# Unread products at waits of the matrix engine, and one weight rounding moved on the vector engine

### Which function is being tuned?

```python
def attn(x, w_qkv, w_out, q_gamma, k_gamma):      # NH = 16 heads, HD = 32
    q, k, v = split(x @ w_qkv)                    # 512 x 1536
    q = rope(rmsnorm(q, q_gamma)); k = rope(rmsnorm(k, k_gamma))
    s = where(causal, q @ k.T / sqrt(HD), -1e30)
    return (softmax(s) @ v) @ w_out

def ffn(x, weight):                               # 512 x 512
    # both operands: per block of 128, scaled by max|.|/448, rounded to fp8 e4m3, scaled back
    return quant_dequant(x) @ quant_dequant(weight).T

x = x + attn(layernorm(x), ...)
x = x + ffn(layernorm(x), weight)
```

### What does the change do?

A new helper `keep_warm` issues n products of 128 x 128 by 128 x 512 into a PSUM bank; nobody reads their result, and the next real product in that bank overwrites it. It is called in `first_steps` (20 products), in `late_steps` (11), in `last_step` (27) and in `body` for the first step of each of the batches 1 to 3 (2 each). Where `first_steps` had loops over `scores(0, 0, u)`, the same calls stand in the same order, with the products between them. On DVE `wffn_round(0)` moves from ahead of `row_max(0, 0, 0)` to behind the fourth unit of `row_max(1, 1, u)`.

```diff
+            def keep_warm(bank, n):
+                for _ in range(n):
+                    pe.matmul(bank[:], wqkv_hi[:, 0, 0:P], wqkv_hi[:, 0, 0:N], start=True, stop=True,
+                              skip_group_check=True)
 # late_steps
-                for u in range(3):
-                    scores(s, 2, u)
+                scores(s, 2, 0)
+                scores(s, 2, 1)
+                keep_warm(slot[0], 3)
+                scores(s, 2, 2)
                 transpose_qk(s + 1)
-                for u in range(3, 6):
-                    scores(s, 2, u)
+                keep_warm(slot[0], 4)
+                scores(s, 2, 3)
+                keep_warm(slot[0], 1)
+                scores(s, 2, 4)
+                keep_warm(slot[0], 3)
+                scores(s, 2, 5)
 # last_step
                 late_transpose(2)
+                keep_warm(tp[0], 6)
                 last_out(3, (3,))
+                keep_warm(tp[0], 3)
                 late_ffn(2)
                 for w in range(3, len(LATE)):
                     late_transpose(w)
+                    keep_warm(tp[0], 6)
                     late_ffn(w)
 # first_steps, PE
+                keep_warm(sp_[1], 5)
                 transpose_qk(1)
...
                 project(3, 3, 1, [2])
-                for u in range(4, 6):
+                keep_warm(pv, 3)
+                scores(0, 0, 4)
+                keep_warm(pv, 1)
+                scores(0, 0, 5)
+                project(3, 3, 1, [3])
+                scores(0, 0, 6)
+                keep_warm(pv, 1)
+                for u in range(7, 10):
                     scores(0, 0, u)
-                project(3, 3, 1, [3])
-                for u in range(6, 11):
-                    scores(0, 0, u)
+                    keep_warm(pv, 2)
+                scores(0, 0, 10)
+                keep_warm(pv, 4)
                 transpose_max(0, 0)
 # body
                         if k == 2:
+                            if hg == 0:
+                                pe.wait_ge(s_mneg, s + 1)
+                                keep_warm(sp_[0], 2)
                             attend(s, hg, range(0, 4), 4, True, False, (False,))
 # first_steps, DVE
                 rotated(1)
-                wffn_round(0)
                 row_max(0, 0, 0)
                 qk_lo(1)
...
                 ln_shift(1)
-                for u in range(NS):
+                for u in range(0, 4):
+                    row_max(1, 1, u)
+                wffn_round(0)
+                for u in range(4, NS):
                     row_max(1, 1, u)
```

### Where does the old version spend its time?

How to read it: one execution, slowest core, us unless ns; L and a number is a source line. 1 busy time by engine, 2 the same in 40 slices (tenths; PEclk the granted TensorE clock), 3 DMA queues, 4 the chain that set the end, 5 groups by cost and what they waited for, 6 DMA issues and landing times.

```text
span 522.2 us, 8990 instructions
## 1 busy us (share of the span) xinstructions
PE 469.8 (90%) x3210; PEld 347.8 (67%) x3210; DVE 397.9 (76%) x1029; ACT 223.7 (43%) x477; POOL 279.7 (54%) x197
## 2 busy tenths in 40 slices
PE   1996898999899999898998999898999987899866
PEld 1996585849485877566685867566686854458744
DVE  5899649786889867878784766878764788775882
ACT  2732255554534436253433536253433336154540
POOL 5376704682928383683918283684927268231362
PEclk9999559999999999999998999999999999899998
DMA  8716103442345130403372130403352040602002
GB/s 249 247 47 155 42 0 93 135 98 53 91 130 135 41 82 12 99 15 91 125 216 55 38 85 11 97 17 95 111 146 57 13 101 10 163 21 103 1 0 80
DMA packets 31900, 43.88 MB, mean 84 GB/s; under 512 B 7408, under 2 KB 12400, under 8 KB 31856
## 3 DMA queue, kind: packets, MB, share of 16 engines
q1 hardware_dynamic: 26048, 36.36, 26.0%
q10 hardware_dynamic: 5808, 6.95, 4.7%
HBM read 13.80 MB, written 4.19 MB: 34 GB/s over the span
## 4 chain that ended last, share of the span: by engine, by line
PE 59%; DVE 24%; issue 5%; POOL 4%; ACT 4%; ACTq 2%; DMA 2%; SPq 0%; POOLq 0%; DVEq 0%
PE sp L509 6%; PE tp L533 6%; DVE sp L1280 6%; PE pv L553 5%; PE gp L479 5%; PE dn L553 5%; PE gp L480 5%; PE gp L481 5%; PE tp L528 3%; ACTq L346 2%; PE tp L494 2%; DVE qkT_lo L1269 2%; PE sp L425 2%; ACT prob L968 2%; PE sp L427 2%
## 5 line engine op out<-in xcount | busy, mean ns | idle before, releaser
L1280 DVE CUSTOM_DVE_ANT_0 sp<-sp,mask_q 128x128 f32<-128x128 f32 (+3 forms) x256 | 121.4, 511 | 50.3 <-PE sp L509 48.5
L968 ACT ACTIVATE prob<-tp 128x512 f32<-128x512 f32 x150 | 83.4, 601 | 75.2 <-PE tp L533 72.9
L479 PE MATMUL gp<-wqkv_hi,hT_hi 128*128 128x384 f32 x248 | 88.9, 359 | 2.9 <-DVE hT_lo L1248 1.4
L509 PE MATMUL sp<-k_stack,q_stack 96*128 96x128 f32 (+3 forms) x256 | 78.9, 366 | 11.5 <-DVE rowmax L1280 11.3
L1684 POOL TENSOR_TENSOR ss<-ss,half_neg 128x32 f32<-128x32 f32 (+1 forms) x17 | 87.9, 5171 | 2.0 <-DVE ss L1521 1.7
L480 PE MATMUL gp<-wqkv_lo,hT_hi 128*128 128x384 f32 x248 | 84.8, 342 | 0.0
L481 PE MATMUL gp<-wqkv_hi,hT_lo 128*128 128x384 f32 x248 | 84.5, 341 | 0.0
L1693 POOL TENSOR_TENSOR rot<-qk,rope_c 128x512 f32<-128x512 f32 x30 | 39.0, 1320 | 72.7 <-ACT qk L943 68.8
L533 PE MATMUL tp<-q_stack,k_stack 97*128 97x384 f32 (+2 forms) x240 | 71.2, 377 | 0.0
L509 PEld LDWEIGHTS sp<-k_stack,q_stack 96*128 96x128 f32 x256 | 46.0, 200 | 27.5 <-DVE rowmax L1280 25.4
L943 ACT COPY qk<-gp 128x256 f32<-128x256 f32 x62 | 23.3, 375 | 83.3 <-PE gp L481 81.3
(11 more groups left out here) (245 smaller groups left out, 868.9 us busy)
## 6 DMA issues: line engine op xcount, KB each, us to landing
q_stack<-qkT_hi SPq DMA_DIRECT2D x128, 64.0 KB, 2.0
k_stack<-qkT_hi SPq DMA_DIRECT2D x100, 64.0 KB, 2.0
q_stack<-qkT_lo SPq DMA_DIRECT2D x64, 64.0 KB, 2.0
out<-x SPq DMA_DIRECT2D x16, 256.0 KB, 2.2
k_stack<-qkT_lo SPq DMA_DIRECT2D x48, 64.0 KB, 2.0
x<-in_L_attn_x SPq DMA_DIRECT2D x3, 1024.0 KB, 5.6
xh<-in_L_attn_x ACTq DMA_DIRECT2D x2, 1024.0 KB, 5.8
k_stack<-qkT_hi ACTq DMA_DIRECT2D x28, 64.0 KB, 2.1
```

The costliest lines, as they stand in the source:

```text
L479: pe.matmul(dst, a_hi[:, i, :], w_hi[:, i], start=(i == 0), stop=False)
L509: mm = pe.matmul(bank[:, lo:lo + width], q_st[:, j, t * P:(t + 1) * P], k_st[:, j, 0:width], start=(i == 0), stop=True, skip_group_check=True)
L968: act.activation(prob[:, v, :], tp[v % 2][:], ACT.Exp, scale=SM_SCALE).then_inc(s_exp, 1)
L1280: ins = dve.tensor_tensor_reduce(out=src, in0=src, in1=mask_q[:, N - w:N], scale=1.0, scalar=NEG, op0=ALU.add, op1=ALU.max, accum_out=m[:, ...
```

### How long did it take before?

| | before |
|---|---|
| time, median of 3 runs | 521.17 us |
| the profiled execution's own time | 523.99 us |
| its span in the trace | 522.2 us |
| PE busy | 469.8 us (90%) |
| DVE busy | 397.9 us (76%) |
| POOL busy | 279.7 us (54%) |
| ACT busy | 223.7 us (43%) |
| share of PE in the chain that ended last | 59% |
| share of DVE in that chain | 24% |
| mean granted clock of PE | 0.967 |

### Did it help?

New time over old: 0.9915, so faster.

| | before | after |
|---|---|---|
| time, median of 9 runs | 521.17 us (518.58 to 523.14) | 517.23 us (514.48 to 518.49) |
| ratio, after to before | | 0.9915, 95% interval 0.9888 to 0.9943 |
| the profiled execution's own time | 523.99 us | 517.23 us |
| its span | 522.2 us | 515.4 us |
| mean granted clock of PE | 0.967 | 0.993 |

The account below looks back on a forecast made before the run. PE at half its clock was taken to set the pace where the change acts first. Sum: 521.2 - 8.5 (first steps) - 1.5 (end) - 0.2 = 511 us, with a range of 506 to 517 us.

Parts of the forecast that it names:

- That PE runs at half its clock after its short waits, and that products in the waits prevent it: From 52 to 78 us: clock 0.53 and 0.55 after microsecond idles between score units; products filling the waits keep it up.
- That the first steps gain about 8.5 us, with the rounding falling where DVE idled 5.23 us: 52 to 78 us: about 5.9 us from 65 us on, 1.5 us before, about 1 us from the moved rounding.
- That the rounding is shorter where POOL is idle: Rounding's new place on DVE: shorter than now, as POOL is idle there; its first sum took 2.28 us before.
- That the move is a gain at all: First row maxima: moving the rounding away frees DVE about 1 us earlier; it lands where DVE idled 5.23 us.
- The end: End of the kernel: gains about 1.5 us, products going from 0.43 to 0.24 us, less what six products overrun.
- The late steps: Late steps: they hang on transfers issued by ACT, so the gain is only 0 to 0.5 us.
- The dip near 280 us, and the six products in `body`: Dip near 280 us gives 1.3 us; six products in `body`, at 0.24 us, cost 1.4 us.
- The rival: Clock falls nevertheless, a quarter to a third of 15 to 27 us of products exposed: about 526 us; chance slower 0.04.

### Why the prediction missed: the wait that was to hide the rounding lay ahead of its new place

The kernel gained 4.4 us (ratio 0.9915; 517.23 us), where 10 us and a time of 511 us were predicted. The main cause: the unread products on PE, the matrix engine, keep its clock at 2.4 GHz and are worth 8.5 us by themselves (ratio 0.9836, 512.6 us, with the products added and the rounding left in its old place), but moving the weight rounding on DVE, the vector engine, in between the row maxima of step 1 takes about half of it back. In the trace of the whole change PE waits 2.05 us for the row maximum behind the rounding, at 65.8 us, and then its granted clock is 0.53 for the 7 us to 74 us.

- **That PE runs at half its clock after its short waits, and that products in the waits prevent it.** Right. The clock of the first stretch went from 0.53 to 1.00; with the products alone it is 1.00 over the whole execution. The Trainium skill, "TensorE: Matmul & The Clock Gate", section "A second HAM failure mode: psum-queue depth-cycling", describes short idle times between groups of products that make the clock swing between its levels. The trace agrees: before the change, PE's waits behind 49 us were 1.00 and 1.10 us long, and the clock fell near 53 us.
- **That the first steps gain about 8.5 us, with the rounding falling where DVE idled 5.23 us.** This is the step that failed. The wait of 5.23 us stood ahead of the third unit of row maxima, and the rounding was moved behind the fourth. The trace of before shows it: the row with the wait is of a unit 256 columns wide, and the units behind the new place are 384 columns wide and more. Besides, the wait was measured with PE at half clock; at full clock it is 2.62 us. In its new place the rounding takes 2.6 us, PE runs out of scores that it can make with two banks, and waits 2.05 us. Measured gain in the traces, from the start to step 1's maxima: 2.7 us, against 7.1 us with the products alone. With the products alone the whole kernel lies inside the predicted range.
- **That the rounding is shorter where POOL is idle.** Right in itself: 0.69 us for each of its three sums instead of 2.28 and 1.83 us for the worst two. It did not help, as the old place cost little: with the rounding gone from there DVE stood idle for 4.63 us until PE's first scores came, and it reached step 0's maxima only 0.65 us earlier (5.85 against 6.50 us behind the start of its sum of the rotated parts), where 1 us was predicted.
- **That the move is a gain at all.** Moved alone it changed nothing (ratio 1.0009, 0.9981 to 1.0037). With the products and the rounding placed behind the second unit of row maxima instead of the fourth, PE's wait shrank to 0.70 us, the clock held in the trace, and the kernel took 514.3 us, still longer than the 512.6 us with the rounding in its old place.
- **The price of the wait.** From step 0's to step 1's maxima the whole change takes 19.4 us and the products alone 14.6. When eight more unread products bridged the same wait, the stretch took 16.4 us although the wait for DVE stayed. So about 1.9 us of the 4.8 us lost were the wait and 2.9 us the half clock behind it.
- **The end.** 1.5 us predicted, 1.53 us in the traces, as 0.43 us for a product became 0.24 us.
- **The late steps.** Put at 0 to 0.5 us, because the chain of waits ran there through transfers that ACT issues. Measured 1.85 us from step 13 to 14 (30.40 to 28.55 us), so this term was too small. In an execution without these products the clock was 0.61 over 13 us, the stretch took 31.9 us, and the chain of waits ran there through PE's scores and products with v and not through those transfers.
- **The dip near 280 us, and the six products in `body`.** Predicted gain 1.3 us, cost 1.4 us. The traces show 1.21 us gained, but neither of the two profiled executions of other kernels without products there (the rounding moved alone; the first 20 products alone) had the dip, so how often it is gained stays open. The products cost 0.4 us in the step of batch 3 (36.1 us with them, 35.7 without). In the steps of batches 1 and 2 they cost nothing: these take 30.4 and 29.1 us in the executions with full clock there, with the products as without.
- **The size of the base.** The dips were read from one profiled execution with a mean clock of 0.967 and 523.99 us; others of the same kernel lay between 0.964 and 0.980. This one was 2.8 us over the median, and no term allowed for it. Its clock stayed at half until 76 us; in the profiled execution with only the 44 later products, which has the same work in the first steps, it was back at 65 us, and step 1's maxima came at 76.2 us instead of 80.2. The 8.5 us put on the first steps, and the 7.1 us found there against that trace, are for one of the longer falls.

The rival, that the clock falls all the same and the 64 products stick out as pure cost, did not come about: PE's busy time rose by 3.0 us while the span fell by 6.8 us. By its own numbers (a quarter of 15 us to a third of 27 us) its price would have been 525 to 530 us, where about 526 us was given.

### What carries over to other kernels?

Where the granted clock falls behind short waits, unread products in those waits can pay for themselves: 64 of them, some 15 us of PE at full clock, made this kernel 8.5 us shorter. They have to end before the awaited event; where PE did not have to wait, two of them cost 0.4 us. But one wait left open undoes part of it, and a wait made elsewhere in the same change counts as one left open: look for what each moved operation now stands in front of, unit by unit and with its bank count, and not for idle time in the same stretch. A wait measured at half clock can be much shorter once the clock is up: 5.23 us became 2.62 us. And a single trace of a kernel whose clock falls can be one of its longer executions, so a gain read from it wants the spread between executions beside it.

### What did the runs show of the hardware?

- The fall and return of the clock did not go by the length of a wait or of a busy stretch alone. Before the change, a wait of 2.36 us of PE up to 44.16 us was not followed by a fall (the clock was 1.00 to 52 us), while waits of 1.00 and 1.10 us some microseconds later were, and so was the one of 2.05 us after the change. Before, PE was busy without a break from 62 to 76 us and the clock stayed at 0.50 all the while. With only the rounding moved, PE was busy in the same way from 60 us on, and the clock was back at 1.00 by 64 us; with only the 44 later products it was busy without a break from 62 to 66 us, and the clock was back at 65 us. After the change it stayed at half for about 7 us. The times of one kernel spread with this: the kernel before lay between 518.58 and 525.27 us, against 512.15 to 512.87 us for the products alone, where the mean clock was 0.999 or 1.000 in every run.
- The same wait, 0.91 us before and 0.93 us with only the first 20 products, ahead of the products with v near 270 to 280 us, was followed by a fall of the clock in the first and by none in the second.
- A 128x512 sum of two SBUF operands on DVE takes 0.69 us alone, and took 2.28 us and 2.29 us while POOL worked on SBUF tensors. The Trainium skill, "SBUF — State Buffer", section "Who interferes with whom", says that a DVE instruction with two SBUF inputs contends with a GpSimd instruction that reads SBUF, and that the contention is an exclusive lock on the ports that the two share. The trace agrees: with the rounding behind the second unit, POOL's product ran from 61.56 to 63.85 us, and DVE's sum, begun at 62.12 us, ended at 64.41 us, 0.56 us after it.
